# B and C selected in plain fp32 from a double-buffered xd, with a new order of the batches, in a Mamba and SwiGLU layer

**Profiler page.** One profiled execution on the slowest core, in us unless ns is written; L12 is line 12 of the kernel. 1 busy time (PEld: TensorE's weight loads), 2 busy tenths in 40 slices (PEclk: granted clock), 3 DMA queues, 4 the chain that ended last, 5 costly groups with the idle time before them and its releaser, 6 DMA issues.

```text
span 516.5 us, 5714 instructions
## 1 busy us (share of the span) xinstructions
PE 450.0 (87%) x1754; PEld 204.5 (40%) x1754; DVE 462.3 (89%) x425; ACT 430.8 (83%) x822; POOL 421.4 (82%) x201
## 2 busy tenths in 40 slices
PE   7989796978999799978999799978999699668885
PEld 6433232532363135432363135432363135323563
DVE  5969799989999989989998989989998989999953
ACT  3588996699889997999889997999889997797722
POOL 8869999787988978897988978897988978998500
PEclk9999989896999789996999789996999789987999
DMA  8070708400661035500661035500660035400000
GB/s 238 16 158 7 162 4 199 123 2 0 162 150 34 1 68 136 143 0 1 164 155 29 1 78 131 138 0 1 164 159 26 0 80 135 112 6 16 0 22 21
DMA packets 27390, 39.29 MB, mean 76 GB/s; under 512 B 3832, under 2 KB 10072, under 8 KB 27360
## 3 DMA queue, kind: packets, MB, share of 16 engines
q1 hardware_dynamic: 25168, 38.38, 31.4%
q10 hardware_dynamic: 2192, 0.55, 0.5%
HBM read 3.27 MB, written 2.10 MB: 10 GB/s over the span
## 4 chain that ended last, share of the span: by engine, by line
PE 44%; ACT 20%; DVE 17%; issue 9%; POOL 7%; DMA 2%; SPq 0%; POOLq 0%; DVEq 0%; ACTq 0%
DVE state L1501 11%; PE dense_ps L533 9%; PE dense_ps L587 7%; ACT decay_ps L846 6%; POOL prod L1278 4%; PE y_ps L506 4%; PE dense_ps L594 3%; PE dense_ps L535 2%; DVE state L1511 2%; PE dense_ps L565 2%; PE y_ps L504 2%; ACT x L852 2%; ACT L846 2%; PE c_ps L490 2%; DVE g_act L1567 2%
## 5 line engine op out<-in xcount | busy, mean ns | idle before, releaser
L1501 DVE TENSOR_TENSOR_SCAN state<-decay_ps,prod 128x512 f32<-128x512 f32 x256 | 295.6, 1205 | 26.8 <-ACT decay_ps L846 23.2
L1278 POOL TENSOR_TENSOR prod<-du_rep,b_rep 128x2048 f32<-128x2048 f32 x62 | 281.6, 4547 | 10.7 <-DVE state L1501 10.0
L846 ACT ACTIVATE decay_ps<-delta_rep,a_neg 128x512 f32<-128x512 f32 x252 | 167.3, 682 | 14.2 <-DVE state L1501 13.1
L1511 DVE TENSOR_TENSOR state<-state,c_ps 128x1536 f32<-128x1536 f32 (+1 forms) x63 | 117.8, 1870 | 2.7 <-ACT c_rep L901 1.5
L506 PE MATMUL y_ps<-state,gather 128*32 128x512 f32 x504 | 81.1, 721 | 7.6 <-DVE state L1511 5.5
L1309 POOL TENSOR_TENSOR state<-state,c_rep 128x512 f32<-128x512 f32 x48 | 61.2, 1275 | 17.1 <-ACT c_rep L901 12.7
L533 PE MATMUL dense_ps<-h_t,tap_t 128*128 128x512 f32 x128 | 57.6, 593 | 1.2 <-ACT h_t L920 1.2
L490 PE MATMUL c_ps<-bc,pick 64*128 64x512 f32 x64 | 35.4, 554 | 14.2 <-DVE state L1511 14.2
L490 PEld LDWEIGHTS c_ps<-bc,pick 64*128 64x128 f32 x64 | 13.1, 205 | 58.5 <-DVE state L1511 32.7
L533 PEld LDWEIGHTS dense_ps<-h_t,tap_t 128*128 128x128 f32 x128 | 23.6, 189 | 28.7 <-issue 27.2
L1304 POOL TENSOR_TENSOR z_wm<-z_ln,u 128x512 f32<-128x512 f32 x15 | 19.2, 1282 | 16.7 <-ACT z_ln L896 16.5
(11 more groups left out here) (220 smaller groups left out, 715.1 us busy)
## 6 DMA issues: line engine op xcount, KB each, us to landing
du_rep<-z_wm SPq DMA_DIRECT2D x64, 256.0 KB, 4.9
delta_rep<-z_ln SPq DMA_DIRECT2D x64, 256.0 KB, 4.8
out_dram<-y_out SPq DMA_DIRECT2D x7, 256.0 KB, 5.0
state<-L_attn_in_proj_w_in ACTq DMA_DIRECT2D x1, 256.0 KB, 3.5
x_all<-L_attn_x_in SPq DMA_DIRECT2D x1, 256.0 KB, 4.0
state<-L_ffn_w_gate_in SPq DMA_DIRECT2D x1, 192.0 KB, 9.5
state<-L_ffn_w_up_in SPq DMA_DIRECT2D x1, 192.0 KB, 3.6
state<-L_ffn_w_down_in SPq DMA_DIRECT2D x1, 192.0 KB, 4.6
```

The lines of the kernel that those rows point to most:

```text
L846: A(decay_ps[n % DECAYS][:, :], decay_ps[n % DECAYS][:, :] if spread_first else delta_rep[:, h, c, :], ACT.Exp, scale=a_neg[:, col:col + 1 ...
L1278: TT(prod[quad % 2][:, :, :], du_rep[:, h, :, :], b, ALU.mult).then_inc(prod_ready, 1)
L1501: dve.tensor_tensor_scan(state[n // BLOCKS % 2][:, n % BLOCKS, :], decay_ps[n % DECAYS][:, :], prod[n // BLOCKS % 2][:, n % BLOCKS, :], 0. ...
L1511: TT(state[quad % 2][:, mine, :], state[quad % 2][:, mine, :], c_ps[:, :].unsqueeze(1).broadcast_to([P, BLOCKS - mine.start, T]), ALU.mult ...
```

**Timings so far.**

| | us |
|---|---|
| median of 3 runs | 518.4 (518.27 to 518.41) |
| the profiled execution | 518.28 |
| its span | 516.5 |
| TensorE (PE) busy in it | 450.0 |
| VectorE (DVE) busy | 462.3 |
| ScalarE (ACT) busy | 430.8 |
| GpSimd (POOL) busy | 421.4 |

**Task.**

```python
h = x * rsqrt(mean(x * x) + 1e-5) * norm_w
xs, res = split(h @ in_proj_w.T)
u = silu(causal_conv4(xs) + conv_b)              # 256 channels
x_dbl = u @ x_proj_w.T                           # 64 + 16 + 16 columns
delta, Bm, Cm = split(x_dbl, [64, 80])
delta = softplus(delta @ dt_proj_w.T + dt_proj_b)
state = exp(delta * A) * state + (delta * u) * Bm   # 16 states for each of the 256 channels
y = (sum(state * Cm) + u * D) * silu(res)
x = layernorm(2 * x + y @ out_proj_w.T)
x = layernorm(x + (silu(x @ wg.T) * (x @ wu.T)) @ wd.T)   # x here is the line above
```

**Patch.**

`pick` becomes an fp32 tensor built in place by GpSimd, without the copy by ScalarE and without the ones for the last 32 rows. `bc` goes; `xd` is a pair, one for each parity of the batch, and is copied from PSUM once. The matmuls for B and C read rows 64 to 95 of `xd` in fp32. The job `low` of GpSimd goes. The lists of the first, the steady and the last batch, the PSUM banks of the jobs and the number of filler matmuls (`stir`) are changed on all four engines. The core of the diff, with the steady list of TensorE:

```diff
-        pick = sb("pick", [P, 2 * CHUNKS, P], f32r)
+        pick = sb("pick", [P, 2 * CHUNKS, P])
-        xd = sb("xd", [P, T])
-        bc = pair("bc", [P, T], f32r)
+        xd = pair("xd", [P, T])
...
-                mm(c_ps[:, :], pick[R:, CHUNKS + quad % CHUNKS, :], bc[it.now][R:, :], start=True, stop=True
+                mm(c_ps[:, :], pick[R:XC, CHUNKS + quad % CHUNKS, :], xd[it.now][R:XC, :], start=True, stop=True
...
-                    it.wait(pe, xd_ready, 1, 1, 1)
-                    last = mm(ps[:, :], dt_t[:, n, :], xd[0:R, :], start=True, stop=True)
+                    it.wait_taken(pe, "xd")
+                    last = mm(ps[:, :], dt_t[:, n, :], xd[it.next][0:R, :], start=True, stop=True)
                 elif kind == "b":
-                    if n == 0:
-                        it.wait(pe, low_ready, 1, 1, 1)
-                    last = mm(ps[:, :], pick[R:, n, :], bc[it.next][R:, :], start=True, stop=True)
+                    it.wait_taken(pe, "xd")
+                    last = mm(ps[:, :], pick[R:XC, n, :], xd[it.next][R:XC, :], start=True, stop=True)
...
             def steady_batch(it):
-                stir(it, "h", 2)
-                job(it, "h")
+                stir(it, "h", 1)
                 sum_states(it, QUADS - 1, -1)
                 spread_c(it, 0)
+                job(it, "h")
                 job(it, "proj")
                 job(it, "xs0")
+                job(it, "res0")
+                spread_c(it, 1)
+                job(it, "xs1")
                 sum_states(it, 0)
-                spread_c(it, 1)
-                job(it, "res0")
-                job(it, "xs1")
                 job(it, "res1")
                 job(it, "xd")
+                sum_states(it, 1)
                 spread_c(it, 2)
-                sum_states(it, 1)
...
             def take_xd(it):
                 it.wait_full(act, "xd")
-                it.wait(act, low_ready, 1, 0, 1)
-                A(xd[:, :], it.ps("xd")[:, :], ACT.Copy).then_inc(xd_ready, 1)
-                it.take(A(bc[it.next][R:, :], it.ps("xd")[R:, :], ACT.Copy), "xd")
+                it.wait(act, c_ready, QUADS, -1, QUADS)
+                it.take(A(xd[it.next][:, :], it.ps("xd")[:, :], ACT.Copy), "xd")
...
-                act.wait_ge(consts0, 7)
-                A(pick[:, :, :], pick0, ACT.Copy).then_inc(pick_ready, 1)
...
-            def low(it, quad=0):
-                if it.k0 == -1:
-                    pool.wait_ge(rs_ready, 2)
-                else:
-                    it.wait(pool, prod_ready, QUADS, 0, quad + 1)
-                it.wait_taken(pool, "xd")
-                TT(bc[it.next][XC:, :], xd[XC:, :], bc[it.next][XC:, :].bitcast(f32), ALU.subtract).then_inc(low_ready, 1)
-                it.wait(pool, low_ready, 1, 1, 1)
```

More of the change, by code:

```diff
@@ L137, in mamba_swiglu_postln @@
         in_tap = cut(P, HALVES * TAPS * M).rearrange("p (h j m) -> p h j m", h=HALVES, j=TAPS)
-        pick0 = delta_rep[:, 1, 0:2, :].rearrange("p c t -> p (c t)").rearrange("p (j k) -> p j k", k=P)
         g = sb("g", [P, HALVES, T])
@@ L201, in mamba_swiglu_postln @@
         taken = [sem(f"taken{i}") for i in range(DENSE)]
-        xd_ready = sem("xd_ready")
-        low_ready = sem("low_ready")
         z_step = sem("z_step")
@@ L265, in mamba_swiglu_postln @@
         JOBS = {
-            "first": ("h xs0 xs1 res0 res1 xd gate0 z0 z1 gate1 b0 b1 gate2 d0 b2 d1 b3").split(),
-            "mid": ("h proj xs0 res0 xs1 res1 xd z0 z1 x1 gate0 d0 gate1 gate2 up0 up1 b0 d1 up2 b1 b2 b3 down").split(),
-            "last": ("proj x1 gate0 gate1 up0 gate2 up1 up2 down").split(),
-        }
-        BANK = {"h": 1, "xs0": 1, "proj": 0, "xs1": 0, "res0": 2, "res1": 1, "xd": 2, "z0": 1, "z1": 0,
-        "x1": 2, "gate0": 1, "up0": 1, "gate1": 0, "up1": 0, "gate2": 2, "up2": 2, "b0": 1, "b1": 0,
-        "down": 0, "b2": 1, "b3": 2, "d0": 2, "d1": 0}
+            "first": ("h xs0 xs1 res1 res0 xd gate0 z0 z1 gate1 gate2 b0 d0 d1 b1 b2 b3").split(),
+            "mid": ("h proj xs0 res0 xs1 res1 xd z0 z1 x1 gate0 d0 gate1 gate2 up0 up1 d1 b0 up2 b1 b2 down b3").split(),
+            "last": ("proj x1 gate0 gate1 up0 up1 gate2 up2 down").split(),
+        }
+        BANK = {"h": 0, "xs0": 1, "proj": 2, "xs1": 0, "res0": 2, "res1": 1, "xd": 2, "z0": 0, "z1": 1,
+        "x1": 2, "gate0": 1, "up0": 1, "gate1": 0, "up1": 0, "gate2": 2, "up2": 1, "b0": 0, "b1": 0,
+        "down": 0, "b2": 2, "b3": 1, "d0": 2, "d1": 2}
         STIR_HEAD = {"h": 13, "xs0": 3, "du0": 4}
@@ L663, in first_batch @@
                 job(it, "xs0")
-                stir(it, "xs1", 1)
+                sum_states(it, 0)
+                stir(it, "res0", 1)
                 spread_c(it, 1)
-                sum_states(it, 0)
                 job(it, "xs1")
+                job(it, "res1")
+                job(it, "res0")
                 spread_c(it, 2)
-                job(it, "res0")
-                stir(it, "res1", 1)
-                job(it, "res1")
+                stir(it, "xd", 1)
                 job(it, "xd")
@@ L674, in first_batch @@
                 job(it, "gate0")
+                job(it, "z0")
                 sum_states(it, 2)
-                job(it, "z0")
                 job(it, "z1")
+                job(it, "gate1")
+                job(it, "gate2")
                 spread_c(it, 3)
-                stir(it, "gate2", 1)
-                job(it, "gate1")
+                job(it, "b0")
                 sum_states(it, 3)
[L682 to L685, removed]
                 spread_c(it, 4)
@@ L689, in first_batch @@
                 sum_states(it, 4)
+                spread_c(it, 6)
+                sum_states(it, 5)
+                job(it, "d1")
+                job(it, "b1")
                 job(it, "b2")
[L691 to L694, removed]
                 spread_c(it, 7)
                 sum_states(it, 6)
+                job(it, "b3")
             def steady_batch(it):
-                stir(it, "h", 2)
-                job(it, "h")
+                stir(it, "h", 1)
@@ L711, in steady_batch @@
                 spread_c(it, 2)
-                sum_states(it, 1)
                 job(it, "z0")
                 job(it, "z1")
+                spread_c(it, 3)
                 job(it, "x1")
+                sum_states(it, 2)
+                sum_states(it, 3)
+                job(it, "gate0")
+                spread_c(it, 4)
+                job(it, "d0")
+                job(it, "gate1")
+                spread_c(it, 5)
+                sum_states(it, 4)
+                job(it, "gate2")
+                job(it, "up0")
@@ new lines, in steady_batch, with last_batch @@
+                job(it, "up1")
+                job(it, "d1")
+                job(it, "b0")
+                sum_states(it, 5)
+                job(it, "up2")
+                spread_c(it, 6)
+                job(it, "b1")
+                job(it, "b2")
+                job(it, "down")
+                spread_c(it, 7)
+                job(it, "b3")
+                sum_states(it, 6)
+            def last_batch(it):
+                spread_c(it, 0)
+                sum_states(it, QUADS - 1, -1)
+                job(it, "proj")
+                stir(it, "x1", 2)
+                spread_c(it, 1)
+                sum_states(it, 0)
+                spread_c(it, 2)
+                job(it, "x1")
+                job(it, "gate0")
+                sum_states(it, 1)
@@ L716, in steady_batch @@
                 spread_c(it, 3)
                 sum_states(it, 2)
+                sum_states(it, 3)
+                stir(it, "up0", 1)
                 spread_c(it, 4)
[L719 to L722, removed]
+                stir(it, "up0", 1)
                 job(it, "gate1")
-                job(it, "gate2")
-                sum_states(it, 4)
+                stir(it, "up0", 1)
                 job(it, "up0")
@@ L727, in steady_batch @@
                 job(it, "up1")
+                stir(it, "up2", 1)
+                stir(it, "gate2", 1)
+                job(it, "gate2")
+                spread_c(it, 5)
+                sum_states(it, 4)
                 spread_c(it, 6)
-                job(it, "b0")
+                job(it, "up2")
                 sum_states(it, 5)
[L731 to L735, removed]
                 job(it, "down")
@@ L738, in steady_batch @@
                 sum_states(it, 6)
[L740 to L777, removed]
             def iteration(it):
@@ L978, in first_batch @@
             def first_batch(it):
-                late_copy()
[L980 to L987, removed]
+                second_half(Iteration(-1))
+                exp_decays(it, 0, 1)
+                second_sum()
+                scale_x(it)
+                second_rest()
@@ L988, in first_batch @@
+                exp_decays(it, 1, 2)
+                hold_res(1)
+                take_b(Iteration(-1), 1)
+                exp_decays(it, 2, 3)
+                take_b(Iteration(-1), 2)
+                late_copy()
```

(214 more changed lines are left out.)

**Forecast.** It took no engine as a hard limit, with VectorE, ScalarE and TensorE close to one, and counted along the chain: 518.4 + 10.3 (C selections) - 4.7 (copy) - 3.7 (order), about 520.3 us; 8 chances in 10 for 513.5 to 525.5.

**Effect.** New time over old: 1.0566, so slower.

The changed kernel takes 548.31 us (546.03 to 550.39, 4 runs) against 518.4: a ratio of 1.0566, 95% interval 1.0519 to 1.0613. It is slower by 29.9 us. The profiled execution took 546.03 us, with a span of 544.0. The kernel before was measured again beside the experiments: 520.8 us beside the first four of them and 518.3 us beside the last two. A difference between times of different groups is therefore uncertain by about 2 us, and the ratios, each taken against the kernel before in the same group, are the fairer comparison. One execution of the kernel with the old lists in plain fp32 was in a slower state (573.27 us, at a granted clock of 0.895 where the others had 0.914 to 0.918) and is left out of its time and ratio.

A forecast was written before the change was run, and what follows sets the result against it.

The forecast's parts named there:

- TensorE, ScalarE and VectorE were all close to a limit: Steady batch of 63 us: VectorE busy 59.08, ScalarE 57.93, TensorE 57.84, none at a hard limit; slower by over 0.2%: 0.50.
- The cost of one selection: TensorE's selecting matmuls, 512 columns: 0.42 us as fp32r, 0.86 as plain fp32, so each costs 0.44 us more.
- the load was estimated at 5.3 us a batch: TensorE, steady batch: twelve selections in plain fp32 add 5.3 us to an engine busy 57.84 of 63.
- only the selections already on the chain would cost: C selections on the chain, 2% of the span or some 24 of 64, about 10.3 us, double and add as much.
- ScalarE's copy to bc gives back 4.7 us: ScalarE's copy to bc, on the chain, goes: 0.59 us eight times, 4.7 us given back.
- nothing was counted for GpSimd's remainder: GpSimd's remainder goes, 1.27 us eight times, 10 us; counted as nothing, since GpSimd has the most room.
- the new order hides 3.7 us: New order of the engines' lists hides an estimated 3.7 us, about a sixth of VectorE's 23.2 us wait for decays.
- The way to the faster side: TensorE's work fills gaps, clock above 0.92, earlier decays save a fifth of 23.2 us: near 514 us; faster by over 0.2%: 0.38.

**Why the prediction was wrong.**

The main cause of the 29.9 us is TensorE's load. The selections, the matmuls with `pick` that spread B and C, take about 0.6 us more of TensorE each in plain fp32 than in fp32r. With the changed kernel's lists kept and only the type of the selections put back to fp32r, the kernel took 521.7 us instead of 548.3, and TensorE was busy for 454.7 us instead of 508.8. In the six steady batches the change brought 40.2 us of new busy time to an engine that had idled for 31.1 us. It could use 20.6 of those, and the other 19.6 us lengthened the batches. The forecast was 520.3 us, with 525.5 as its upper bound.

- That TensorE, ScalarE and VectorE were all close to a limit, and that the time would rather rise, as the selections take more of TensorE: right.
- The cost of one selection, put at 0.44 us (0.86 less 0.42): mis-sized, it measured 0.63 to 0.64 between two 128-row matmuls, and 0.56 as the mean of all 96. The two rows compared were not alike. A matmul of 32 or 64 rows between matmuls of 128 rows costs 0.39 us more than one of 128 rows, in parts on itself and on its neighbours; call this the switch. The 0.42 us of the fp32r selection, a 64-row matmul, held about half of it; the 0.86 us was a 128-row matmul among its like, and held none. A plain fp32 matmul of 64 or 32 rows in the same place takes 1.05 us, with its neighbours' share 1.25. So the load was estimated at 5.3 us a batch for twelve selections, where 6.7 were measured in the steady batches.
- That only the selections already on the chain would cost, 2% of the span or about 24 of the 64, for 10.3 us: this is the step that failed most. A chain tells which work was last in the old balance. The forecast's own figures held the warning, as its 5.3 us of new work a batch just filled the 5.2 us that TensorE idled in the stretch it read (63.00 less 57.84; over the six steady batches the idle time is 5.2 us a batch too). The new work was more than all of the idle time, and the chain moved onto TensorE, from 44% to 80%; the C selections alone are 11% of it, 60 us. With everything of the change but its order, the kernel took 559.5 us, 7.9% and so about 40 us more than the kernel before, not 10.3.
- That ScalarE's copy to bc gives back 4.7 us, being on the chain: wrong. In the old order, with fp32r selections and without the copy and the remainder, the kernel took 520.5 us against 520.8 for the kernel before, a ratio of 1.0024 (0.9992 to 1.0056). That nothing was counted for GpSimd's remainder was right. Whether the copy was worth anything once TensorE set the time, no run shows.
- That the new order hides 3.7 us: it hid more, and only in part by the way forecast. It took the time from 559.5 to 548.3 us. In the six steady batches TensorE idled for 16.2 us with the old order and for 10.6 with the new one, and it was also busy for 7.7 us less. With fp32r selections the same order gave nothing (521.7 against 520.5 us).
- The way to the faster side, that the new work fills gaps and keeps the clock above 0.92: in the steady batches the clock did go from 0.91 to 0.93 and 20.6 us of gaps were filled, but that was about half of the 40.2 us of new busy time.

The switch is not what the change added: the kernel before paid it as well, with 64 rows. With plain fp32 selections over all 128 rows, where `pick` is zero in the rows added, the changed kernel took 524.7 us. This does not show that the switch is worth the 23.6 us. TensorE was busy for 39.0 us less (508.8 to 469.8), and by an estimate from the traces 10 us of that are the switch and 29 the clock, as TensorE was busy for 89 us at 1.2 GHz with 32 rows and for 32 us with 128.

The Trainium skill, on its page "FP8 and Floating Point Precision", section "TensorE Precision Notes", has true FP32 as four passes through the array. The trace agrees: plain fp32 over 128 rows is two records of 0.43 us each, 0.85 in all, against 0.22 for the fp32r selection over 128 rows, about four times as much.

**What to carry to other kernels.**

Before calling a cost "off the chain", add up the idle time of the engine that gets it over the repeated stage, and compare: here 31 us free, 40 us of new work. Price a matmul from a row with the same rows and the same neighbours, from start to start, not from the same width alone. A selection matrix with few live rows was cheaper here when it was padded with zero rows to the 128 of its neighbours: 23.6 us in this kernel in plain fp32, 8.2 in fp32r. By the estimates below, half or more of the gain in plain fp32 came with a higher granted clock, for which the cause is open, so elsewhere it has to be measured. When a small edit of TensorE's list changes the time, compare the time it is busy at each clock before crediting the edit.

**What the runs showed of the hardware that was not expected.**

- A matmul of 32 or of 64 rows between matmuls of 128 rows and 128 columns cost 0.39 to 0.40 us of TensorE at the full clock beyond one of 128 rows, the same for both numbers of rows in plain fp32, and the same in fp32r for 32 rows. Beside the sums over partitions, with 32 columns, it cost 0.15 to 0.19 us. In the stream of 128-row matmuls the second record starts 0.43 us after the first; behind a change of rows that first step is 0.53 us. Why it is longer was not tested.
- The mean granted clock over the span rose with the rows of the selections, in plain fp32 with the same list: 0.913 with 32 rows, 0.925 with 64, 0.965 with 128, although TensorE's busy share fell from 94% to 93% and 90%. It sits at either 2.4 or 1.2 GHz, and TensorE was busy at 1.2 GHz for 89, 75 and 32 us. The time went with it even with nothing changed: four executions of the changed kernel at 0.913, 0.910, 0.904 and 0.902 took 546.0, 547.0, 549.6 and 550.4 us. By that slope the step from 0.913 to 0.965 would be worth about 20 us; by the slope of the kernel with 128 rows (523.65 us at 0.965, 526.38 at 0.952) about 11. So as an estimate the clock is between half and nearly all of the 23.6 us. What in the rows moves it was not tested.
